# Graph-network kernel: loops written out, and the attention-sum stage shared out differently among the engines

## The diff under test

Loops over chunks, which were loops of the engines with a few turns written out, are written out in full. The indices of the indirect DMAs are read from the whole index tensor and no longer from a small ring that ScalarE fills. In the segment sums along edges the second scan becomes one multiply-add: a mask `opening` (bf16, made by one more scan per chunk in layer 0) times the carry, plus the first scan. The carry weights of layer 0 are stored to HBM and loaded again in the attention sums, and so are layer 0's sums for the logits stage. In the attention sums GpSimd multiplies and adds the heads and subtracts the mean; TensorE transposes one set of rows and adds the residual with an identity matmul; ScalarE copies the state out of PSUM and takes the roots of seven chunks at once; the stage has a depth of 13 turns, where it had 5.

```diff
-def gather(pool, k, table, ring, index_ring, slot):
+def gather(pool, k, table, ring, index, n, slot):
...
-                                in_offset=bass.IndirectOffsetOnAxis(ap=index_ring[:, slot, q:q + 1], axis=0)
+                                in_offset=bass.IndirectOffsetOnAxis(ap=index[:, n * Q + q:n * Q + q + 1], axis=0)
...
+def dve_carry_weights(dve, k, carry, c):
+
+    groups = spread(flat(k.first_all[:, c:c + 1, :]), GROUPS, F)
+    for way, (pattern, col) in enumerate(((FORWARD, c + 1), (FORWARD_BEFORE, c))):
+        last = dve.scalar_tensor_tensor(carry[:, way, :].rearrange("p (g f) -> p g f", g=GROUPS), groups,
+                                        k.last_col[:, col:col + 1],
+                                        k.carry_base[:, pattern, :].rearrange("p (g f) -> p g f", g=GROUPS),
+                                        ALU.is_equal, ALU.mult)
+    return last
...
-def dve_scan(dve, k, c, columns, carry, sums):
+def dve_sums(dve, k, c, alone, carry, sums):
+
     dve.wait_ge(*k.carried.at(c + 1))
-    dve.tensor_tensor_scan(sums, flat(k.same[:, bass.ds(c, 1), 0:SPAN]), columns, carry, ALU.mult, ALU.add
-                           ).then_inc(k.scanned.sem, 1)
+    dve.scalar_tensor_tensor(sums, flat(k.opening[:, c:c + 1, :]), carry, alone[:], ALU.mult, ALU.add
+                             ).then_inc(k.scanned.sem, 1)
...
@@ layer0, VectorE
                     for c in turn.late(0):
+                        dve.wait_ge(*k.c_stored[c.place].at(c.uses + 1))
+                        dve_carry_weights(dve, k, weights[:, c.place, :, :], c.n).then_inc(k.c_weights.sem, 1)
+                        order.note(dve.tensor_tensor_scan(flat(k.opening[:, c.n:c.n + 1, :]), flat(k.same[:, c.n:c.n + 1, 0:SPAN]),
+                                                          zeros[:], 1.0, ALU.mult, ALU.add))
                         dve_scan_alone(dve, k, s, c.n, columns)
...
@@ layer1_sums
-    LATEST = 5
+    BATCH, KEPT = 7, 10
+    LATEST = 6 + BATCH
...
             def _(pool):
-                    for c in turn.late(5):
-                        pool.wait_ge(*k.e_ln.varied.at(c.n + 1))
-                        pool.tensor_tensor(t[c.place].inv, var[:, c.place, :], power[:], ALU.pow
-                                           ).then_inc(k.e_ln.rooted.sem, 1)
+                    for c in turn.late(5):
+                        pool.wait_ge(*k.e_totalled.at(c.n + 1))
+                        if c.n >= KEPT:
+                            pool.wait_ge(*k.e_out.at(c.n - KEPT + 1))
+                        pool.tensor_tensor(centred[:, c.n % KEPT, :, :], state_of(c).rearrange("p (q f) -> p q f", f=F),
+                                           spread(mean[:, c.place, :], Q, F), ALU.subtract).then_inc(k.e_ln.centred.sem, 1)
                     for c in turn.late(2):
                         pool.wait_ge(*k.summed.at(c.n + 1))
+                        order.settle(pool.tensor_tensor(msg[:, c.place, :, :], raised[:, c.place, :, :],
+                                                        spread(inv[:, c.place, :], 2 * Q, F), ALU.mult))
...
+                        heads = msg[:, c.place, :, :].rearrange("p (q h) f -> p q h f", h=2)
+                        pool.tensor_tensor(rows[:, c.place, :].rearrange("p (q f) -> p q f", f=F), heads[:, :, 0, :],
+                                           heads[:, :, 1, :], ALU.add).then_inc(k.rows_ready.sem, 1)
...
             def _(act):
                     for c in turn.late(4):
+                        act.wait_ge(*k.projected.at(c.n + 1))
+                        act.activation(state_of(c), projected[c.place], ACT.Copy).then_inc(k.e_state.sem, 1)
...
+                    for c in turn.late(6):
+                        if closes_batch(c):
+                            act.wait_ge(*k.e_ln.varied.at(c.n + 1))
+                            at = c.n // BATCH % RING
+                            act.activation(dev[:, at, :], var[:, at, :, :].rearrange("p n q -> p (n q)"), ACT.Sqrt,
+                                           bias=k.eps[:], scale=1.0 / F).then_inc(k.e_ln.rooted.sem, 1)
...
             def _(pe):
                     for c in turn.late(3):
...
+                        pe_turn(pe, k, rows[:, c.place, :], columns[c.place]).then_inc(k.columns_ready.sem, 1)
                     for c in turn.late(4):
...
+                            pe.matmul(projected[c.place][:, at], s.sums[:, c.place, at], k.w1[:], start=True, stop=False)
+                            last = pe.matmul(projected[c.place][:, at], k.ident[:], state_of(c)[:, at], start=False, stop=True)
...
                     for c in turn.late(3):
+                        pe.wait_ge(*k.c_loaded[c.place].at(c.uses + 1))
+                        pe_carry(pe, k, weights[:, c.place, :, :], s.alone, c.n, s.last(c.place), carry[c.place])
...
             def _(dve):
+                    for c in turn.late(3):
+                        dve_scan_alone(dve, k, s, c.n, columns[c.place])
                     for c in turn.late(1):
                         dve.wait_ge(*k.raised.at(c.n + 1))
                         order.settle(dve.tensor_reduce(total[:, c.place, :], raised[:, c.place, :, :], AX, ALU.add))
                         dve.reciprocal(inv[:, c.place, :], total[:, c.place, :]).then_inc(k.summed.sem, 1)
                     for c in turn.late(3):
-                        dve_scan_alone(dve, k, s, c.n, columns[c.place])
+                        dve_sums(dve, k, c.n, s.alone, carry[c.place], s.sums[:, c.place, :])
+                    for c in turn.late(LATEST):
+                        at = c.n // BATCH % RING
+                        if c.n % BATCH == 0:
+                            dve.wait_ge(*k.e_ln.rooted.at(c.n // BATCH + 1))
+                            order.settle(dve.reciprocal(std[:, at, :, :].rearrange("p n q -> p (n q)"), dev[:, at, :]))
+                        dve.wait_ge(*k.e_stored[c.place].at(c.uses + 1))
+                        dve.scalar_tensor_tensor(out[:, c.place, :, :], centred[:, c.n % KEPT, :, :], 0.0,
+                                                 spread(std[:, at, c.n % BATCH, :], Q, F), ALU.max, ALU.mult).then_inc(k.e_out.sem, 1)
+                    for c in turn.late(6):
+                        dve.wait_ge(*k.e_ln.squared.at(c.n + 1))
+                        dve.tensor_reduce(var[:, c.n // BATCH % RING, c.n % BATCH, :], squares[:, c.place, :, :], AX, ALU.add
+                                          ).then_inc(k.e_ln.varied.sem, 1)
                     for c in turn.late(4):
+                        dve.wait_ge(*k.e_state.at(c.n + 1))
+                        order.settle(dve.tensor_reduce(total2[:, c.place, :], state_of(c).rearrange("p (q f) -> p q f", f=F), AX, ALU.add))
+                        dve.tensor_scalar(mean[:, c.place, :], total2[:, c.place, :], 1.0 / F, None, ALU.mult).then_inc(k.e_totalled.sem, 1)
-                    for c in turn.late(4):
-                        dve.wait_ge(*k.projected.at(c.n + 1))
-                        order.settle(dve.tensor_tensor(x2[:, c.place, :, :].rearrange("p q f -> p (q f)"),
-                                                       flat(k.state[:, bass.ds(c.n, 1), :]), projected[c.place], ALU.add))
-                        ln_centre(dve, k, k.e_ln, x2[:, c.place, :, :], Q, t[c.place])
...
```

More of the change, by code:

```diff
@@ L123, in close @@
         self.before += self.k * turns
[L125 to L136, removed]
@@ L139, in chunks @@
[L139 to L156, removed]
+def chunks(n, start=0, ring=RING):
+    for at in range(n - start):
+        yield at + start, at % ring, at // ring
@@ L159, with chunks_ahead, __init__ @@
+def chunks_ahead(n):
+    for c in range(n):
+        yield c, c % RING, c // RING, c + RING < n
 class Chunk:
-    def __init__(self, at, base=0, again=True, ahead=True, gather_ahead=True):
-        self.n = base + at
+    def __init__(self, at, NC):
+        self.n = at
         self.place, self.uses = at % RING, at // RING
         self.slot, self.slot_uses = at % SLOTS, at // SLOTS
-        self.first, self.again, self.ahead, self.gather_ahead = False, again, ahead, gather_ahead
-        self.slot_again = True
@@ L171, in alone @@
[L171 to L188, removed]
+        self.first, self.again, self.slot_again = at == 0, at >= RING, at >= SLOTS
@@ L207, in skewed @@
[L207 to L217, removed]
+        return [Chunk(at, self.NC)] if 0 <= at < self.NC else []
@@ L218, in skewed @@
+def skewed(NC, depth):
+    for t in range(NC + depth):
         yield Turn(NC, t)
@@ L381, in build @@
             ring = inner.enter_context(nc.sbuf_tensor("dest_ring", [P, SLOTS, Q, F], F32))
[L382 to L388, removed]
+            prepare_edges(k, ring)
+            gather_destinations(k, ring)
+        k.opening = sb("opening", [P, NC, SPAN], BF16)
+        layer0(k)
+        layer1_logits(k)
         layer1_softmax(k)
@@ L469, in pe_turn @@
     return last
-def dve_scan_alone(dve, k, t, c, columns):
```

(163 more changed lines are left out.)

227 lines of the change are left out of this document (109 added, 118 removed).

## The program it belongs to

```python
h = jnp.maximum(_layernorm(x, axis=-1), 0.0)
x = x + _L0_gnn_ref(h, L0_gnn_W, src, dst)          # segment_sum(h[src], dst) @ W
h = jnp.maximum(_layernorm(x, axis=-1), 0.0)
x = x + _L1_gnn_ref(h, edge_attr3_2x32, src, dst, ...)
h = jnp.maximum(_layernorm(x, axis=-1), 0.0)
x = x + _L2_gnn_ref(h, edge_index, ...)             # two mean aggregations
h = jnp.maximum(_layernorm(x, axis=-1), 0.0)
x = x + _L3_gnn_ref(h, src, dst, ...)               # aggregation with self loops
...
# the end of _L1_gnn_ref (2 heads):
msg = jax.nn.softmax(en * r_feat * alpha, axis=-1)
g_agg = jax.ops.segment_sum(msg, dst, num_segments=n)
g_sum = jnp.sum(g_agg, axis=1)
rst = (feat + g_sum) @ W1 + b1
```

## Baseline

| | before |
|---|---|
| median of 3 runs | 4061.3 us (4061.09 to 4061.93) |
| profiled execution | 4058.02 us, span 4056.2 us |
| granted TensorE clock, mean | 0.64 |
| GpSimd busy | 2904.2 us (72%) |
| VectorE busy | 2299.6 us (57%) |
| TensorE busy, matmuls | 2033.2 us (50%) |
| ScalarE busy | 873.8 us (22%) |

### Its profile

The page is one execution under the profiler, slowest core; times in us unless marked ns, Lnnn a source line. Parts: engine busy times, 40 slices in busy tenths (PEclk is TensorE's granted clock), DMA queues, the critical chain, the costliest instruction groups (busy, mean ns, idle before and its releaser), DMA issues. The chain is left out here.

```text
span 4056.2 us, 43668 instructions
## 1 busy us (share of the span) xinstructions
PE 2033.2 (50%) x9296; PEld 1567.3 (39%) x9296; DVE 2299.6 (57%) x5283; ACT 873.8 (22%) x2390; POOL 2904.2 (72%) x2945
## 2 busy tenths in 40 slices
PE   1990005555577888366588886666662111111111
PEld 0220004444466766355466665555551111111111
DVE  4994557777877777699644443788881111111111
ACT  1001223333323333122233333333330000000000
POOL 5777757777677777166677775777767777777777
PEclk9995555555578787565699998555555555555555
DMA  5002334444422222122244443333331000000000
GB/s 108 13 13 75 108 117 106 130 131 131 124 56 63 65 60 65 36 70 68 63 140 142 142 142 116 90 100 103 101 94 26 16 17 18 18 18 18 18 19 14
DMA packets 253123, 299.13 MB, mean 74 GB/s; under 512 B 63545, under 2 KB 152016, under 8 KB 253046
## 3 DMA queue, kind: packets, MB, share of 16 engines
q1 hardware_dynamic: 165260, 254.90, 19.5%
q0 software_dynamic: 87808, 43.64, 8.1%
HBM read 164.71 MB, written 135.88 MB: 74 GB/s over the span
## 5 line engine op out<-in xcount | busy, mean ns | idle before, releaser
L423 POOL DMA_INDIRECT l_ring<-table,l_index_ring x784 | 756.4, 965 | 290.0 <-issue 238.3
L423 POOL DMA_INDIRECT dest_ring<-x,dest_index_ring x392 | 408.5, 1042 | 156.9 <-issue 118.9
L423 POOL DMA_INDIRECT l1a_ring<-table,l1a_index_ring x392 | 396.9, 1013 | 144.9 <-issue 119.2
L423 POOL DMA_INDIRECT l2b_ring<-table2b,l2b_index_ring x392 | 385.1, 983 | 146.3 <-issue 119.2
L2152 POOL DMA_INDIRECT out<-l_out,l_store_ring x392 | 388.2, 990 | 119.4 <-issue 119.4
L423 POOL DMA_INDIRECT l2a_ring<-table,l2a_index_ring x392 | 381.5, 973 | 122.9 <-issue 119.2
L486 DVE TENSOR_TENSOR_SCAN l_alone<-same,bank 128x256 f32<-128x256 f32 (+1 forms) x98 | 66.9, 682 | 654.1 <-PE bank L468 654.1
L468 PE MATMUL bank<-ident,l_ring 128*128 128x128 f32 x98 | 33.7, 447 | 709.8 <-DMA l_ring<-table,l_index_ring 709.8
L468 PEld LDWEIGHTS bank<-ident,l_ring 128*128 128x128 f32 x98 | 14.1, 203 | 724.1 <-DMA l_ring<-table,l_index_ring 724.1
L468 PE MATMUL bank<-ident,l_rows 128*128 128x128 f32 x98 | 33.7, 448 | 483.9 <-ACT l_rows L1141 483.9
L468 PEld LDWEIGHTS bank<-ident,l_rows 128*128 128x128 f32 x98 | 14.1, 203 | 498.1 <-ACT l_rows L1141 498.1
(11 more groups left out here) (351 smaller groups left out, 6551.6 us busy)
## 6 DMA issues: line engine op xcount, KB each, us to landing
table<-dest_table SPq DMA_DIRECT2D x49, 264.0 KB
l_n_h<-table SPq DMA_DIRECT2D x49, 264.0 KB, 3.1
dest_xin<-x SPq DMA_DIRECT2D x49, 256.0 KB, 2.7
l_n_x<-x SPq DMA_DIRECT2D x49, 256.0 KB, 4.0
l_ring<-table,l_index_ring POOLq DMA_INDIRECT x784
nodes_after<-l_n_x SPq DMA_DIRECT2D x49, 256.0 KB, 3.2
table<-l_n_out SPq DMA_DIRECT2D x49, 256.0 KB
l1a_attr<-edge_attr SPq DMA_DIRECT2D x49, 256.0 KB
```

The source lines that it names most:

```text
L423: pool.indirect_dma_start(out=ring[:, slot, q, :], out_offset=None, in_=table, in_offset=bass.IndirectOffsetOnAxis(ap=index_ring[:, slot, ...
```

## On the chip

Slower: a run takes 2.2% more time than it did.

The changed kernel takes 4151.6 us (4150.2 to 4156.1) against 4061.6 us for the kernel before (four runs of each): a ratio of 1.0216, interval 1.0200 to 1.0232. It is slower by some 90 us, where 47 us less was forecast. The profiled execution has a span of 4148.4 us, 92.2 us more than before.

What follows compares the result with a forecast made beforehand. Gather stages were taken as bound by GpSimd starting indirect DMAs, attention sums by GpSimd waiting for VectorE. There 49 x 1.17 is 57 us, less about 10 us for drain and loads: 47 us off, 4014 us, between 3970 and 4046.

Steps and rivals of the forecast that it cites:

- leave layer 0 out: Gather stages: bound by GpSimd starting indirect DMAs, whose number stays; only the attention-sum stage can move.
- the loads at their other end: Attention sums: the two extra loads, with eight more drain turns, cost about 10 us.
- the forecast's own term: Attention sums: GpSimd waits 90.8 us for VectorE; a shorter turn saves 57 us, less about 10 us: 47 us off.
- 2.45 us a turn of VectorE's work: Attention sums: centring, two carry-weight products and residual addition go, second scan becomes multiply-add; about 3.2 us of work left.
- 4.5 us a turn: Attention sums: expected turn after the change, from 5.67 us, over 49 turns.
- hold-ups of up to 1 us: Attention sums: GpSimd passes can delay VectorE's new multiply-add and output scaling by up to 1 us each.
- GpSimd's four passes: Attention sums: GpSimd drops its power, takes centring and head sum, and has some 3.2 us of work a turn.
- The way to the slower side: Attention sums: GpSimd delays both VectorE passes and the carry is late; 6.0 us a turn, about 4088 us; slower 0.09.
- The written-out loops: Whole kernel: longer straight-line code costs or saves a few us, either way.

## Review

### Why the prediction was wrong

**The step that failed was to leave layer 0 out.** The prediction took the gather stages as bound by GpSimd's indirect DMAs, left their number alone, and said that only the attention sums could move. True of the kernel before, this did not carry over: the change also gives layer 0 two stores per chunk, the carry weights and the sums, and the forecast priced only the loads at their other end. They stand in the sync engine's program ahead of the store of the updated nodes and of the load of the next ones, and the second waits for the end of the chunk's sums. The nodes' store went out at 907.22 us, 0.4 us after the sums were done, though its data had been ready at 901.6 us; the load behind it landed 3.5 us after VectorE was free for it. VectorE, sync engine and load then formed a circle of 12.5 us a turn, more than the 10.1 us that a turn takes where the gathers alone set the pace (with the two stores moved: eight gathers of 0.96 us and eight gaps of 0.30 us), so layer 0 grew from 528.1 to 641.8 us: 113.7 us, against a loss of 92.2 us for the whole span.

**The main cause is the place of that wait, as the runs show.** With the two stores moved behind the node stores and loads, and nothing else altered, the kernel took 4018.5 us, a ratio of 0.9902 to the kernel before, and layer 0 took 520.1 us. With only the bare wait put back in the old place, no transfer with it, it took 4125.0 us. With the order of the change and four node buffers in place of two it took 4034.4 us. VectorE's extra scan (0.69 us a chunk) and the extra 256 KB of traffic per chunk were in all three, so they are not the cause by themselves. Within the circle the scan, less what the cheaper sums give back, is an estimated 0.43 of the 12.5 us.

**Where a reading of the profile could have found it.** The kernel before had little room here: VectorE's addition to the loaded nodes already waited 31.0 us in 45 chunks for that load, so a later load meant a later VectorE. The largest other wait in VectorE's turn, which could take up a delay, was 42.9 us for ScalarE, some 1 us a turn (42.9 over 45, an estimate); after the change 5.5 us of it were left. The load was issued at 904.38 us in a turn of the kernel before; anything put ahead of it in the sync engine's program with a release more than 1 us later, as the sums' end at 906.54 us is, could be expected to lengthen the turn, and the bare wait put back alone did so.

**The attention sums, the forecast's own term, were right in mechanism and nearly in size.** GpSimd waited 90.8 us for VectorE there, and 2.45 us a turn of VectorE's work were to go. Forecast were 4.5 us a turn and 47 us off; measured were 4.83 us, from 5.67, and 39.8 us off (282.6 to 242.8 us). The 4.5 us was not added up: it lay between 3.2 us of work and hold-ups of up to 1 us for each of VectorE's two passes with both tensors in SBUF. Those passes measured 0.96 us for the multiply-add, where about 0.4 was set down, and 1.04 us for the output scaling, where it had taken 0.42. GpSimd's four passes were sized too low as well: 3.60 us a turn (1.21, 1.05, 0.72 and 0.62) where some 3.2 was set down. With the 1.22 us that GpSimd still waits for VectorE's mean in the turn shown, they make up the turn. The waits of GpSimd for VectorE fell from 90.8 to 52.1 us.

The Trainium skill, page "SBUF — State Buffer", section "SBUF: two separate sides", states that a VectorE instruction with two SBUF inputs and a GpSimd instruction that reads SBUF exclude each other for a whole instruction. The traces agree: the same multiply-add took 0.49 us in layer 0, where GpSimd only starts gathers, and 1.01 us in the attention sums beside a GpSimd pass that ended 0.28 us before it. In 47 of the 49 chunks of the attention sums it ended 0.28 us after an overlapping GpSimd pass; in the last chunk, with no such pass beside it, it took 0.49 us again.

**The remainder.** The way to the slower side that the prediction named, a turn of 6.0 us in the attention sums, did not come about. The logits and softmax took 17.2 us more, almost all of it in the gathers themselves (413.5 us busy against 396.9); with the stores moved they still took 14.3 us more than before. What slows these gathers was not tried and stays open; the loads of layer 0's sums, which the change adds to this stage, are one candidate. The written-out loops cost nothing that shows between two gathers: GpSimd's gap there stayed at 0.30 us, while instruction loading rose from 0.59 to 2.10 MB. That the kernel with the stores moved, 4018.5 us, comes so near the 4014 us forecast is in part luck: its logits stage is 14.3 us longer than before, its layer 0 is 8.0 us and the part ahead of layer 0 4.3 us shorter, and none of these three was in the sum.

### What to carry to other kernels

A store that waits for the end of a turn must not stand in the sync engine's program ahead of a load that the next turn needs and that has no room: put it last, or make the ring deep enough that the load does not depend on that turn. Before adding a transfer to an engine's in-order program, read which of its later issues has no room, by the idle time that ends with that load (here 31.0 us), and price the new wait's release time against that issue. And when a change touches several stages, price each stage in which it adds an instruction or a wait, not only the one in which it saves.

### What the runs showed of the hardware

The sync engine, which here only waits and issues DMAs, held the pace of a whole stage: one wait in its program, without a transfer, cost 106.6 us over 49 chunks. None of that is seen as busy time: an issue shows as 0.3 to 0.5 us, and the node load landed a median 4.0 us after it in the kernel before, 3.3 us with the bare wait put back. The Trainium skill, page "Perfetto Trace Analysis", section "Per-instruction lifecycle", says that semaphore waits and a DMA's whole data movement lie outside the window the profiler reports. The trace agrees: the node load shows as 0.46 us at its issue, and VectorE could start 3.1 us after that issue began.
